# Two of sixteen context transfers issued on ScalarE's queue in a gated cross-attention block on eight cores

## Chip, cores and metric

The kernel runs on the 8 cores of one Trainium2 chip (trn2). Every core works on its own 256 of the 2048 token rows; nothing passes between cores. The metric is the device time in microseconds of the slowest core.

## What is computed

Cut to what matters, with `x` of 2 x 1024 x 2048 and the context of 2 x 2048 x 2048, both float32:

```
q1 = fake_quant(layernorm(x))          # rounded to 256 steps
q2 = fake_quant(ctx)
x  = x + tanh(g_xattn) * (q1 @ q2)
h  = layernorm(x)
base = h @ base_W.T                    # 2048 x 2048
w  = renormalised top-2 of softmax(h @ router_W.T)   # 8 experts
inc = sum over experts of w * ((h @ lora_A) @ lora_B)
x  = x + tanh(g_ffn) * (base + 2 * inc)
```

Each core needs its 256 rows of x (2 MB), the whole context of its batch (16 MB) and the whole of base_W (16 MB).

## The kernel before

The order of every engine's work is written out by hand, engine by engine, in one block for each; engines wait on semaphores.

**Transfers.** All go through SP's queue, in this order: the scalars (3 KB, L341), x in four transfers (L344: two groups of 128 rows, each in two halves of 1024 columns, so 128 rows of 4 KB a transfer), then the context in 16 pieces (L345 to L348). A piece is 512 of 2048 context rows by 512 columns, laid out so that a partition gets 8 KB, 1 MB in all. Five staging buffers (`cst`, CS = 5) hold pieces, so `load_ctx` (L316) waits from piece 5 on until ScalarE has converted piece q - 5 (`cu_ready`). Weight pieces of 0.5 MB are queued behind context pieces 5, 9, 11, 12 and 15 (`W_AFTER`, L55), and the rest of the weights after the context.

**x.** VectorE (DVE) takes the statistics of a row group in four chunks of 512 columns as its halves land (`x_stats`, L502), forms mean and variance, and ScalarE (ACT) gives the root (L385); DVE makes scale and bias of the quantisation (`x_scale`, L511), DVE and ACT convert the group to uint16 and DVE widens it to bf16 (L524, L389, L532). TensorE (PE) transposes it (L813), and ACT and DVE copy it back to SBUF (L394, L536). This is done for group 0 first, then for group 1; in DVE's order all of it stands ahead of the first context piece.

**Context.** For each piece ACT scales it to uint16 (`ctx_to_u16`, L396; instruction at L405), DVE widens it to bf16 (L544) and adds it to a column sum (L554, L558), and PE multiplies it with both row groups (`unit_piece`, L816; instruction at L825, 8 matmuls of 512 columns). In ACT's program the conversion of piece 0 stands behind the work on x. Four pieces make a column block of the first result. After the last piece of a block PE sums its columns (L842); DVE adds the block to x (`x1_block`, L560; L563 and L573) between two context pieces; PE transposes the new x (L864), and ACT and DVE split it in two parts (L418, L655). From piece 7 on PE puts products of the second layer with raw (not yet normalised) x between the pieces (`raw_piece`, L875; L855 to L857), for which DVE makes the low part of the weights (`w_lo`, L635).

**After the context.** The rest is the second layer: PE multiplies weight pieces with the split x, three matmuls for each product, up to the end; DVE adds the results to x (L702) and SP stores them.

The program of ScalarE begins at L378 with a wait for the scalars, the tanh of the two gates (L380, for which its table is loaded) and a square root on a spare cell, so that the next table is loaded (L381). DVE computes some constants from scalars and gates (L706 to L714) before its first statistics of x.

Of the kernel before, what the change touches and what calls it, by code (L numbers as in the profile page):

```python
# [14 lines left out]
P = 128  # L15
# [9 lines left out]
NC = NB * CP  # L25
# [70 lines left out]
def build(nc, x, ctx, wt, ar, lb, scal, out):  # L96
    es = ExitStack()
    with es:
        def at(name, off, shape, dt):
            return nc.alloc_sbuf_tensor_at(name, shape, dt, offset=off)  # L100
# [4 lines left out]
        def sem(name):  # L105
            return es.enter_context(nc.semaphore(name))
# [24 lines left out]
        cst = [at(f"ctx_stage{s}", CST + 8 * KIB * s, [P, PK, NW], F32) for s in range(CS)]  # L131
# [98 lines left out]
        c_in = [sem(f"c_in{s}") for s in range(CS)]  # L230
# [51 lines left out]
        def cols(n):  # L282
            return slice(n * NW, (n + 1) * NW)

        def tok(m):
            return slice(m * P, (m + 1) * P)

        def half(h):
            return slice(h * D // 2, (h + 1) * D // 2)
# [15 lines left out]
        def staged(i):  # L305

            if i < NRAW:
                return wraw[i], w_in[i], 16
            r = (i - NRAW + RING_FIRST) % RING
            return wring[r], w_in[NRAW + r], 16 * ((i - NRAW) // RING + 1)  # L310
# [3 lines left out]
        @block.sync  # L314
        def _(sp):
            def load_ctx(q):  # L316
                if q >= CS:
                    sp.wait_ge(cu_ready, q - CS + 1)
                sp.dma_start(cst[q % CS][:, :, :].rearrange("p k n -> p (k n)"), ctx[q * P:(q + 1) * P, :])\  # L319
                    .then_inc(c_in[q % CS], 16)  # L320

            def load_w(i):
                if i >= NRAW + RING:
                    sp.wait_ge(wl_ready, i - RING + 1)
                elif i >= NRAW:

                    q = NC - RING + i - NRAW
                    sp.wait_ge(pe_unit, M * (q + 1))
                    if q < NC - 1:
                        sp.wait_ge(csum_ready, (CP - 1) * (q // CP) + max(q % CP, 1))  # L330
                    else:
                        sp.wait_ge(col_done, NB)
                to, landed, _ = staged(i)
                sp.dma_start(to[:, :], wt[i * P:(i + 1) * P, :]).then_inc(landed, 16)

            def store(n):
                for m in range(M):
                    sp.wait_ge(c_added, M * n + m + 1)
                    sp.dma_start(out[tok(m), cols(n)], xg[:, m, cols(n)]).then_inc(out_stored, 16)

            sp.dma_start(sc[:, :], scal).then_inc(s_const, 16)  # L341
            for m in range(M):
                for h in range(2):
                    sp.dma_start(xg[:, m, half(h)], x[tok(m), half(h)]).then_inc(x_in[m][h], 16)  # L344
            for q in range(NC):  # L345
                load_ctx(q)
                for i in W_AFTER.get(q, ()):
                    load_w(i)  # L348
            load_w(NRAW)
            sp.wait_ge(cu_ready, NC)  # L350
            sp.dma_start(arr[:, :, :].rearrange("p k n -> p (k n)"), ar).then_inc(ar_in, 16)
            for i in range(NRAW + 1, NP):
                load_w(i)
                if i == NRAW + RING - 1:
                    sp.wait_ge(tc_ready, M)
                    sp.dma_start(lbr[:, :], lb).then_inc(lb_in, 16)
            for n in range(NB - 1):
                store(n)
            store(NB - 1)
            sp.wait_ge(out_stored, 16 * M * NB)  # L360
# [15 lines left out]

        @block.scalar
        def _(act):  # L378
            act.wait_ge(s_const, 16)
            act.activation(th[:, :], sc[:, 4:6], ACT.Tanh).then_inc(s_gate, 1)  # L380
            act.activation(spare[:, :], s1, ACT.Sqrt)  # L381
# [117 lines left out]
        def _(dve):  # L499
# [130 lines left out]
            def w_lo(i):  # L630
                src, _, _ = staged(i)
                dve.wait_ge(wh_ready, i + 1)
                if i >= HL:
                    dve.wait_ge(w_used, i - HL + 1)
                dve.tensor_tensor(wl[i % HL][:, :], src[:, :], wh[i % HL][:, :].bitcast(F32),  # L635
                                  ALU.subtract).then_inc(wl_ready, 1)
# [167 lines left out]
        def _(pe):  # L804
# [70 lines left out]
            def raw_piece(i):  # L875
                _, pp = PIECES[i]
                pe.wait_ge(wl_ready, i + 1)
                for kk in range(WK):
                    k, part = WK * pp + kk, slice(kk * NW, (kk + 1) * NW)
                    for m in range(M):  # L880
                        if k % PK == 0:
                            pe.wait_ge(rl_ready, M * (k // PK) + m + 1)
                        ins = three(bank(0, m), rh[:, k, tok(m)], rl[:, k, tok(m)],
                                    wh[i % HL][:, part], wl[i % HL][:, part], k == 0, False)
                ins.then_inc(w_used, 1)
# [133 lines left out]
```

## Time and profile before

| | |
|---|---|
| median of 3 runs | 179.32 us (179.32 to 179.81) |
| the profiled execution, its own time | 179.14 us |
| its span on the slowest core (core 2) | 177.4 us |
| spans of the eight cores | 175.3 to 177.4 us |
| busy on core 2: PE / DVE / ACT | 85% / 71% / 53% |
| data moved by a core's DMA engines | 40.04 MB, all but 0.12 MB on one queue (q1) |

The profile is of one execution; its views are printed for the slowest core unless another is named. A timeline row gives the start, the time taken (of several merged instructions together), engine, line, operation, output and input, and in square brackets the idle time of the engine just before it with what ended it; a row without brackets had no such idle time. Engines of the DMA are counted as a mean over 16, and a share over 1 means that packets overlapped.

### The profile page before, as it was taken

Reading aid. Unit: us, or ns where it says so; the run is one execution under the profiler, and the core shown is the slowest. Engines: PE = TensorE matmul, PEld = TensorE weight load, DVE = VectorE, ACT = ScalarE, POOL = GpSimd, SP = SyncE. Lnnn points to the kernel's source line nnn. Section 1 sums busy time; section 2 is a strip of 40 time slices with the busy share of each in tenths; the row PEclk is TensorE's granted clock in tenths of the full one; section 3 lists DMA queues with packets and bytes.
Section 4 is the critical chain, followed back from the end, with each engine's and each line's share of the span. In section 5 each row is a group of like instructions: output and inputs, shape, how many; then the busy total and the mean of one; then the engine's idle time right before and its main releaser. Section 6 shows DMA issues by size and latency. Waiting matters only on the chain.

```text
span 177.4 us, 1963 instructions; the slowest of 8 cores (175.3 to 177.4 us)
## 1 busy us (share of the span) xinstructions
PE 151.1 (85%) x723; PEld 112.7 (64%) x728; DVE 126.8 (71%) x190; ACT 93.7 (53%) x83; POOL 1.7 (1%) x13
## 2 busy tenths in 40 slices
PE   0004599857999998999999999999999999999991
PEld 0003354422665673588888888998888888888880
DVE  2279977987979669997899998966968268940011
ACT  6026875687686569645646659790093472220000
POOL 3000000000000000000000000000000000000000
PEclk9999999999999999999888888899998889999999
DMA  4999999999999999599999454660333356320003
GB/s 114 219 279 327 362 333 343 346 344 333 365 334 349 333 349 327 188 296 311 322 330 367 177 194 148 211 218 20 121 115 122 118 189 197 117 88 0 4 0 118
DMA packets 9081, 40.04 MB, mean 226 GB/s; under 512 B 1136, under 2 KB 1136, under 8 KB 6768
## 3 DMA queue, kind: packets, MB, share of 16 engines
q1 hardware_dynamic: 9072, 39.92, 68.0%
q8 instruction: 6, 0.10, 0.2%
q14 instruction: 3, 0.02, 0.0%
HBM read 37.82 MB, written 2.10 MB: 225 GB/s over the span
## 4 chain that ended last, share of the span: by engine, by line
PE 59%; DMA 30%; ACT 4%; SPq 3%; DVE 2%; issue 0%
DMA ctx_stage<-in_ctx 30%; PE acc L855 9%; PE acc L856 9%; PE acc L857 9%; PE sums_psum L857 5%; PE sums_psum L855 5%; PE sums_psum L856 5%; ACT ctx_u L405 4%; PE acc L932 3%; PE aT_psum L855 3%; PE aT_psum L856 3%; PE aT_psum L857 3%; PE acc L825 2%; SPq L319 2%; PE acc L934 1%; SPq L344 1%
## 5 line engine op out<-in xcount | busy, mean ns | idle before, releaser
L405 ACT ACTIVATE ctx_u<-ctx_stage,scalars,constants 128x2048 uint16<-128x2048 f32 x16 | 33.4, 2092 | 13.8 <-DMA ctx_stage<-in_ctx 13.6
L635 DVE TENSOR_TENSOR w_lo<-w_ring,w_hi 128x1024 fp32r<-128x1024 f32 x26 | 31.2, 1221 | 5.5 <-ACT w_hi L413 5.4
L413 ACT ACTIVATE w_hi<-w_ring 128x1024 fp32r<-128x1024 f32 x26 | 26.7, 1051 | 14.7 <-PE acc L857 7.6
L825 PE MATMUL acc<-ctx_quant,aT 128*128 128x512 bf16 x123 | 30.1, 388 | 4.2 <-DVE ctx_quant L544 3.9
L855 PE MATMUL acc<-w_hi,x1cT_hi 128*128 128x512 f32 x64 | 26.3, 411 | 0.0
L856 PE MATMUL acc<-w_lo,x1cT_hi 128*128 128x512 f32 x64 | 26.3, 411 | 0.0
L857 PE MATMUL acc<-w_hi,x1cT_lo 128*128 128x512 f32 x64 | 26.3, 411 | 0.0
L825 PEld LDWEIGHTS acc<-ctx_quant,aT 128*128 128x128 bf16 x128 | 11.8, 99 | 19.6 <-DVE ctx_quant L544 6.0
L813 PE MATMUL aT_psum<-identity_bf,a_rows 128*128 128x128 bf16 x32 | 3.9, 309 | 18.1 <-DVE a_rows L532 18.1
L544 DVE TENSOR_SCALAR ctx_quant<-ctx_u 128x2048 bf16<-128x2048 uint16 x16 | 11.1, 691 | 7.4 <-ACT ctx_u L405 7.3
L813 PEld LDWEIGHTS aT_psum<-identity_bf,a_rows 128*128 128x128 bf16 x32 | 3.1, 139 | 18.7 <-issue 14.0
L855 PEld LDWEIGHTS acc<-w_hi,x1cT_hi 128*128 128x128 f32 x64 | 13.0, 203 | 2.7
L857 PEld LDWEIGHTS acc<-w_hi,x1cT_lo 128*128 128x128 f32 x64 | 13.0, 203 | 2.7
L856 PEld LDWEIGHTS acc<-w_lo,x1cT_hi 128*128 128x128 f32 x64 | 13.0, 203 | 2.7
L702 DVE SCALAR_TENSOR_TENSOR x_rows<-acc,gate_rstd,x_rows 128x512 f32<-128x512 f32 x4 | 3.0, 752 | 14.7 <-PE acc L857 14.7
L855 PE MATMUL sums_psum<-w_hi,x1cT_hi 128*128 128x512 f32 x32 | 13.3, 416 | 0.0
L857 PE MATMUL sums_psum<-w_hi,x1cT_lo 128*128 128x512 f32 x32 | 13.2, 413 | 0.0
L856 PE MATMUL sums_psum<-w_lo,x1cT_hi 128*128 128x512 f32 x32 | 13.2, 412 | 0.0
L855 PE MATMUL aT_psum<-w_hi,x1T_hi 128*128 128x512 f32 x24 | 10.2, 426 | 0.0
L857 PE MATMUL aT_psum<-w_hi,x1T_lo 128*128 128x512 f32 x24 | 9.4, 392 | 0.0
L856 PE MATMUL aT_psum<-w_lo,x1T_hi 128*128 128x512 f32 x24 | 9.4, 390 | 0.0
L558 DVE TENSOR_TENSOR ctx_sums<-ctx_sums,ctx_quant 128x2048 f16<-128x2048 f16 x7 | 8.6, 1225 | 0.2
(157 smaller groups left out, 231.0 us busy)
## 6 DMA issues: line engine op xcount, KB each, us to landing
ctx_stage<-in_ctx SPq DMA_DIRECT2D x16, 1024.0 KB, 15.5
w_ring<-in_wt SPq DMA_DIRECT2D x26, 512.0 KB, 5.1
w_raw<-in_wt SPq DMA_DIRECT2D x6, 512.0 KB, 16.7
x_rows<-in_x SPq DMA_DIRECT2D x4, 512.0 KB, 7.8
out<-x_rows SPq DMA_DIRECT2D x8, 256.0 KB, 2.6
ar_stage<-in_ar SPq DMA_DIRECT2D x1, 1088.0 KB, 7.4
lb_stage<-in_lb SPq DMA_DIRECT2D x1, 1024.0 KB, 11.7
scalars<-in_scal SPq DMA_DIRECT2D x1, 3.0 KB, 2.0
```

Of the source, the lines that this page charges most:

```text
L319: sp.dma_start(cst[q % CS][:, :, :].rearrange("p k n -> p (k n)"), ctx[q * P:(q + 1) * P, :])\
L405: act.activation(ctxu[:, q % QS, :, :], cst[q % CS][:, :, :], ACT.Identity, scale=inv2, bias=z2).then_inc(cu_ready, 1)
L413: act.activation(wh[i % HL][:, :], src[:, :], ACT.Copy).then_inc(wh_ready, 1)
L544: dve.tensor_scalar(ctxq[:, q % QS, :, :], ctxu[:, q % QS, :, :], TOP, -MID, ALU.min, ALU.add)\
L558: dve.tensor_tensor(to, to, ctxq[:, q % QS, :, :], ALU.add).then_inc(csum_ready, 1)
L635: dve.tensor_tensor(wl[i % HL][:, :], src[:, :], wh[i % HL][:, :].bitcast(F32), ALU.subtract).then_inc(wl_ready, 1)
L813: ins = pe.transpose(tpa[:, k, :], anat[m][:, k * P:(k + 1) * P], idb[:, :])
L825: ins = pe.matmul(acc[c % 2][:, m, :], aT[:, k, tok(m)], ctxq[:, q % QS, kk, :], start=(k == 0), stop=(k == K - 1))
L855: pe.matmul(out_, lh_, rh_, start=first, stop=False)
L856: pe.matmul(out_, lh_, rl_, start=False, stop=False)
L857: return pe.matmul(out_, ll_, rh_, start=False, stop=final)
L932: pe.matmul(arp[m][:, 0:2 * AR], ch[:, k, tok(m)], arv[:, k, :, :].rearrange("p s n -> p (s n)"), start=(k == 0), stop=False, skip_group_c ...
```

## The change

SP's loop over the context pieces begins at piece 2. ScalarE issues the transfers of pieces 0 and 1 itself, to the same staging buffers and with the same semaphores, as the first two instructions of its program. Nothing else is changed.

```diff
@@ block.sync
             for m in range(M):
                 for h in range(2):
                     sp.dma_start(xg[:, m, half(h)], x[tok(m), half(h)]).then_inc(x_in[m][h], 16)
-            for q in range(NC):
+            for q in range(2, NC):
                 load_ctx(q)
                 for i in W_AFTER.get(q, ()):
                     load_w(i)
@@ block.scalar
         def _(act):
+            for q in range(2):
+                act.dma_start(cst[q][:, :, :].rearrange("p k n -> p (k n)"), ctx[q * P:(q + 1) * P, :])\
+                    .then_inc(c_in[q], 16)
             act.wait_ge(s_const, 16)
             act.activation(th[:, :], sc[:, 4:6], ACT.Tanh).then_inc(s_gate, 1)
             act.activation(spare[:, :], s1, ACT.Sqrt)
```

## Rows read from the trace of the kernel before

**Rows 1.** The page of the slowest core: its span, and the chain that ended last.

```profile
span 177.4 us, 1963 instructions; the slowest of 8 cores (175.3 to 177.4 us)
...
PE 59%; DMA 30%; ACT 4%; SPq 3%; DVE 2%; issue 0%
```

**Rows 2.** Cores: span and mean granted TensorE clock of cores 2 and 7.

```profile
core 2: 177.4 us, clock 0.950
...
core 7: 177.1 us, clock 0.950
```

**Rows 3.** Timeline of PE on core 7, the last three idle times before the end.

```profile
38.63 1.90 PE L825 MATMUL acc<-ctx_quant,aT 128*128 128x512 bf16 x8 [1.10 <-DVE ctx_quant L544]
41.69 1.90 PE L825 MATMUL acc<-ctx_quant,aT 128*128 128x512 bf16 x8 [1.16 <-DVE ctx_quant L544]
...
64.55 0.50 PE L855 MATMUL aT_psum<-w_hi,x1T_hi 128*128 128x512 f32 x1 [0.48 <-DVE w_lo L635]
```

**Rows 4.** Timeline of DVE on core 7: x, the first block of x1, pieces 6 and 7.

```profile
9.44 1.29 DVE L504 BATCH_NORM_STATS2 bn_chunks_x<-x_rows 128x6 f32<-128x512 f32 x2 [2.42 <-DMA x_rows<-in_x]
...
13.95 0.69 DVE L504 BATCH_NORM_STATS2 bn_chunks_x<-x_rows 128x6 f32<-128x512 f32 x1
...
32.15 1.28 DVE L563 SCALAR_TENSOR_TENSOR x_rows<-sums_psum,constants,x_rows 128x1024 f32<-128x1024 f32 x1 [1.28 <-PE sums_psum L842]
...
37.88 0.69 DVE L544 TENSOR_SCALAR ctx_quant<-ctx_u 128x2048 bf16<-128x2048 uint16 x1
...
40.95 0.68 DVE L544 TENSOR_SCALAR ctx_quant<-ctx_u 128x2048 bf16<-128x2048 uint16 x1
```

**Rows 5.** Timelines of DVE and PE on core 2: piece 6 and piece 15.

```profile
38.07 0.69 DVE L544 TENSOR_SCALAR ctx_quant<-ctx_u 128x2048 bf16<-128x2048 uint16 x1 [0.76 <-ACT ctx_u L405]
...
69.49 1.90 PE L825 MATMUL acc<-ctx_quant,aT 128*128 128x512 bf16 x8 [0.67 <-DVE ctx_quant L544]
```

**Rows 6.** DMA view: packets by size, issues with KB each and us to landing.

```profile
DMA packets 9081, 40.04 MB, mean 226 GB/s; under 512 B 1136, under 2 KB 1136, under 8 KB 6768
...
ctx_stage<-in_ctx SPq DMA_DIRECT2D x16, 1024.0 KB, 15.5
...
x_rows<-in_x SPq DMA_DIRECT2D x4, 512.0 KB, 7.8
```

**Rows 7.** Stretches of core 7; the last three columns are PE clock, DMA share, GB/s.

```profile
0.00:9.44 9.44, 0.00 (x0) 0.00 (x0) 2.35 (x10) 2.97 (x4) 1.73 (x13) 1.00 0.69 171
0.00:10.90 10.90, 0.00 (x0) 0.00 (x0) 3.78 (x13) 2.97 (x4) 1.73 (x13) 1.00 0.76 189
0.00:14.70 14.70, 0.52 (x6) 0.55 (x7) 6.93 (x23) 4.42 (x6) 1.73 (x13) 1.00 0.80 215
0.00:27.00 27.00, 8.73 (x78) 5.63 (x79) 17.30 (x45) 14.58 (x13) 1.73 (x13) 1.00 0.89 275
25.00:45.00 20.00, 17.21 (x95) 8.17 (x94) 15.72 (x21) 14.64 (x10) 0.00 (x0) 1.00 1.00 344
```

**Rows 8.** Timeline of SP, ACT and DVE on core 7, the first 20 us.

```profile
0.80 1.28 ACT L380 ACT_TABLE_LOAD   x1 [0.80 <-PEq L1013]
...
1.23 1.88 SPq L344 DMA_DIRECT2D x_rows<-in_x  x4
2.55 0.20 ACT L380 ACTIVATE gates<-scalars 128x2 f32<-128x2 f32 x1 [0.46 <-DMA scalars<-in_scal]
...
3.15 16.66 SPq L319 DMA_DIRECT2D ctx_stage<-in_ctx  x6
...
5.73 1.29 DVE L504 BATCH_NORM_STATS2 bn_chunks_x<-x_rows 128x6 f32<-128x512 f32 x2 [2.05 <-DMA x_rows<-in_x]
...
17.38 4.06 ACT L405 ACTIVATE ctx_u<-ctx_stage,scalars,constants 128x2048 uint16<-128x2048 f32 x2
```

**Rows 9.** The tile ctx_stage on core 7 (ns), and a timeline row of core 0.

```profile
L319 SPq DMA_DIRECT2D ctx_stage<-in_ctx x16: 327/328/1197, 3.1 to 51.6; - x16
...
7.21 2.55 DVE L504 BATCH_NORM_STATS2 bn_chunks_x<-x_rows 128x6 f32<-128x512 f32 x4 [3.40 <-DMA x_rows<-in_x]
```

## The prediction, made before the changed kernel ran

> **What bounds the kernel now.** I read first the page's chain, then the idle times of PE, then what DVE does ahead of them. The chain [rows 1] says PE 59% and DMA 30%: until some 65 us it runs along the context's transfers, then along PE. That is core 2, the slowest, and its chain is not that of all cores. So I looked on core 7, only 0.3 us shorter [rows 2], for the last time at which PE stood idle. It waits 1.10 us at 38.63 and 1.16 us at 41.69, before pieces 6 and 7, and after that once, 0.48 us at 64.55 [rows 3]; all else is work without a gap. The end is thus the start of piece 7 on PE plus a fixed amount of work, and whoever makes piece 7 late sets the time.
>
> PE's two waits name DVE's widening. DVE's timeline [rows 4] has the widening of pieces 6 and 7, at 37.88 and 40.95, with no idle time ahead: DVE is working through its own list, with no wait for a context transfer. Followed back, that list hangs on the first column block (32.15, idle 1.28 for PE's column sum), that on PE's products of pieces 0 to 3, which start once x is transposed, and that on x's first row group, whose second half lands at 9.44 after 2.42 us of idleness. From there on nothing on this path waits for the context. **On core 7 the arrival of x's first row group sets the end, with no slack but the 0.48 us at 64.55.** Core 2 differs: its DVE waits 0.76 us for ACT, and so for the transfer, before piece 6, and its PE 0.67 us before piece 15 [rows 5]. There x could be 1.4 us later for nothing, and a faster context would help.
>
> **The change, part by part.** *Removed from SP:* two issues, 0.33 to 1.20 us each [rows 9], so pieces 2 to 4 are issued 0.7 to 2.4 us earlier. They stand behind x in the same queue, so this gains nothing. Piece 5 still waits for the conversion of piece 0.
>
> *Added to ACT:* two issues ahead of everything, 0.7 to 2.4 us by the same row. The table load (0.80, 1.28 us) and the tanh (2.55) move back by that [rows 8]; DVE's constants, behind the tanh, are wanted before the first statistics at 5.73, with 2.05 us of idleness there. At the upper end that is 0.3 us too late for the old arrival of x, but the second half, at 9.44, follows 2.42 us of idleness. Cost: nothing, hidden by DVE's wait for x.
>
> *Moved:* 2.10 MB (two pieces of 1024 KB [rows 6]) that stood behind x now run beside it. This is the term that counts. x's first row group is 1.05 MB. By 9.44 core 7 had moved 171 x 9.44 = 1.61 MB, in all 215 x 14.7 = 3.16 MB by 14.7 us, and its steady rate later is 344 GB/s [rows 7]. No row shows two data queues at once, so I bound how late x becomes:
> - If the engines give x half of the bytes, the first group is there when 2.10 MB have moved. At the old pace that is 11.1 us (189 x 10.9 = 2.06 MB): 1.7 us later.
> - If they alternate packet by packet, x loses more: a context row is a packet of 8 KB (1024 KB over 128 rows), one of x 4 KB (512 KB over 128) [rows 6], so both pieces are through when x's first group is: 3.15 MB, which is also the worst that two pieces can do. At the old pace 14.65 us: 5.2 us later. At 344 GB/s from 2.0 us on (the scalars, 3 KB, had landed by 2.55 [rows 8]) it is 11.15 us: 1.7 us later.
> - The lower end: x is not slowed at all, and the pieces come on top: 0. That x lands earlier has no reason in the edit: its issues stay where they are, at 1.23 us [rows 8], and nothing ahead of them is taken away.
>
> So 0 to 5.2 us. I take 3.4, the middle of 1.7 and 5.2: the packet sizes speak for the packet case, and its pace lies between the old one, which the first 9 us held down, and the steady one.
>
> The Trainium skill's DMA: Bandwidth & Descriptors, section "Queues, rings and completion order", says that each engine takes turns between its queues packet by packet; by that alone the packet case holds. Its section "Rules for kernel authors" says that spreading transfers over SP and ACT brings no bandwidth, since all run on the same 16 engines; by that the old pace would hold too, x would be 5.2 us late and the time 183.7 us. No row here shows either.
>
> What this delays: DVE's statistics of group 0, ACT's root, the quantisation, PE's transposes, DVE's work on group 1, then ACT's conversion of piece 0 (17.38 [rows 8]). Group 1 must be there at 13.95 plus the delay [rows 4]; all of x and both pieces, 4.19 MB, are moved by 17.7 us at the old pace (3.16 MB at 14.7, the rest at 344 GB/s), before 13.95 + 5.2 = 19.15, so it adds no wait. Behind the conversion stand piece 5 on SP and all weights behind it. Piece 0 is done at 17.38 + 2.03 = 19.4 us, with 5.2 us at 24.6; what is issued ahead of piece 5, x and five pieces, is 2.10 + 5.24 = 7.34 MB, and core 7 had moved 275 x 27.0 = 7.43 MB by 27 us [rows 7]. The engines do not run dry: no second cost. Early arrival of pieces 0 and 1 is worth nothing, since ACT converts them only after its work on x.
>
> **Sum**, on core 7: 177.1 + 3.4 - 0.48 = 180.0 us of span, against 177.4 of the slowest core before: +2.6. The profiled execution took 179.14 us, the median 179.32: 181.8 and 182.0. A measurement can tell about 0.3% (0.54 us) from no change.
>
> **Rivals.**
> - *x hardly suffers* (no change). The engines carry the pieces in time in which they stood idle: their share over the first 9.44 us is 0.69 and the rate 171 against 344 GB/s [rows 7], so there is room. Up to 0.8 us of delay cost nothing (0.3 to core 2, 0.48 in the gap), up to 1.3 us nothing measurable: 179.3 us. Against it: x had the engines to itself and was slow all the same, and even with half of the bytes x must see 2.10 MB moved by 10.7 us, on every core. Chance 0.17.
> - *x comes earlier on the late cores* (faster). Core 0 took its four chunks of statistics in one go from 7.21 and was done at 9.76, core 7 at 10.73 [rows 4, 9]. If the mix of two address ranges frees whatever held core 7 back, its path gains up to 0.97 us; the context, sooner too, takes core 2's 0.76 us. Then 0.3 us lie between the cores as before, and the time is 179.3 - 0.76 = 178.5 us. It decides at one point: x's second half before 9.44 us on core 7. With half of the bytes that needs 2.10 MB in the 7.4 us from 2.0, 283 GB/s from the first byte on. Chance 0.12.
> - *ACT's queue starts late* (the change does little). If the table load ran ahead of the two issues, they would come 1.28 us later; at 171 GB/s that is 0.22 MB more for x, some 0.6 us less delay, 181.4 us: still slower, held in the forecast's chance.
>
> **The numbers.** Slower by the delay of x: 0.71, with bounds from 177.1 + 1.7 - 0.48 = 178.3 (+0.9, 180.2 us) to 177.1 + 5.2 - 0.48 = 181.8 (+4.4, 183.7 us). To hold 8 in 10 the range takes in no change and the faster case: 178.6 to 183.8; what is left out is a gain beyond the second rival's and a loss on a core later than core 7. Faster by over 0.3% 0.12, within 0.17, slower 0.71.
>
> **What would show it.** Right: x's second half lands at 11 to 15 us on core 7; the first product on PE, the first column block and piece 7 all move by the same amount; ACT converts pieces 0 to 3 back to back; from 42 us on PE is without gaps as before, and the DMA share stays near 1 until then. The step on sharing is wrong if x lands within a microsecond of its old time; the step on the path is wrong if x is late and piece 7 on PE is not, or if PE has new gaps after it. If the DMA rate falls in 24 to 30 us, piece 5 was issued too late after all.

## The result and the profile after

The change made the kernel slower: 185.19 us (median of 4 runs, 184.91 to 185.47) against 179.43 (4 runs, 179.32 to 179.81), a ratio of 1.0279 with a 95% interval from 1.0238 to 1.032. That is +5.8 us where +2.6 was forecast, and above the top of the range, 183.8. The profiled execution took 184.91 us; its slowest core is now core 1. In the first set of experiments below, one die showed a lower granted clock than the other in nearly every execution of every kernel, the one before among them, so those are told by their traces and medians, without a ratio; there the cores of the die at the higher clock moved alike, from a median span of 172.9 us before to 178.9, 175.2, 179.1 and 177.6 in the order of the text.

The page of the kernel after (slowest core): the span, the shares of the chain that ended last, the two DMA queues that carry data (packets, MB, share of the engines' time), and the issues of ACT's pieces and of x, with the median us from issue to landing at the end.

```profile
span 182.9 us, 1968 instructions; the slowest of 8 cores (180.6 to 182.9 us)
...
PE 78%; DVE 11%; DMA 7%; issue 1%; SPq 0%; ACT 0%; DVEq 0%; ACTq 0%
...
q1 hardware_dynamic: 8784, 37.82, 63.9%
q10 hardware_dynamic: 288, 2.10, 3.7%
...
ctx_stage<-in_ctx ACTq DMA_DIRECT2D x2, 1024.0 KB, 9.1
x_rows<-in_x SPq DMA_DIRECT2D x4, 512.0 KB, 13.7
```

The edit does what it says: 2.10 MB travel on a second queue. Against [rows 6], x took 13.7 us from issue to landing in place of 7.8. The chain of the slowest core, which before was 30% DMA on core 2 [rows 1], is now 7% DMA on core 1. The chain in order of time on core 1 (start, us, what) shows which transfer that is:

```profile
1.71 13.45 DMA x_rows<-in_x
15.18 1.30 DVE bn_chunks_x L507 x2
```

It is x alone, 13.45 us that begin at 1.71: 7.4% of 182.9. No context transfer stands on the chain; behind x it runs along DVE and PE to the end. On core 7 the chain before already began the same way, with a shorter wait:

```profile
1.70 7.72 DMA x_rows<-in_x
```

The clock is not part of it: the cores view gives core 7 a mean granted clock of 0.951, 0.950 before [rows 2].

```profile
core 1: 182.9 us, clock 0.942
...
core 7: 181.6 us, clock 0.951
```

Timeline of DVE on core 7, the lines that answer to [rows 4] (line numbers are 3 higher after the change):

```profile
11.55 1.28 DVE L507 BATCH_NORM_STATS2 bn_chunks_x<-x_rows 128x6 f32<-128x512 f32 x2 [6.00 <-DMA x_rows<-in_x]
15.36 1.29 DVE L507 BATCH_NORM_STATS2 bn_chunks_x<-x_rows 128x6 f32<-128x512 f32 x2 [2.52 <-DMA x_rows<-in_x]
...
19.87 0.69 DVE L507 BATCH_NORM_STATS2 bn_chunks_x<-x_rows 128x6 f32<-128x512 f32 x1
...
37.76 1.28 DVE L566 SCALAR_TENSOR_TENSOR x_rows<-sums_psum,constants,x_rows 128x1024 f32<-128x1024 f32 x1 [1.46 <-PE sums_psum L845]
...
43.49 0.69 DVE L547 TENSOR_SCALAR ctx_quant<-ctx_u 128x2048 bf16<-128x2048 uint16 x1
...
46.55 0.68 DVE L547 TENSOR_SCALAR ctx_quant<-ctx_u 128x2048 bf16<-128x2048 uint16 x1
```

The first half of x's first row group was used at 5.73 us before and is at 11.55 now; the second half went from 9.44 to 15.36: 5.92 us. Then read down: the first column block 32.15 to 37.76 (+5.61), pieces 6 and 7 37.88 to 43.49 and 40.95 to 46.55 (+5.61, +5.60). One shift, made in the first 16 us, is carried through but for 0.31 us. These go where DVE waits for PE's first column sum; the row before and the row after:

```profile
26.08 0.28 DVE L540 TENSOR_SCALAR row_terms<-sums_psum,constants 128x2 f32<-128x2 f32 x1 [1.28 <-PE sums_psum L831]
```

```profile
31.69 0.28 DVE L543 TENSOR_SCALAR row_terms<-sums_psum,constants 128x2 f32<-128x2 f32 x1 [0.97 <-PE sums_psum L834]
```

PE on core 7 shows the same, with the same two idle times as [rows 3]; the third, 0.48 us at 64.55, is gone:

```profile
44.24 1.90 PE L828 MATMUL acc<-ctx_quant,aT 128*128 128x512 bf16 x8 [1.10 <-DVE ctx_quant L547]
47.30 1.90 PE L828 MATMUL acc<-ctx_quant,aT 128*128 128x512 bf16 x8 [1.16 <-DVE ctx_quant L547]
```

Stretches of core 7 (us of PE, weight loads, DVE, ACT and POOL, then PE clock, DMA share and GB/s):

```profile
0.00:9.44 9.44, 0.00 (x0) 0.00 (x0) 1.07 (x8) 2.97 (x4) 1.73 (x13) 1.00 0.71 217
0.00:15.36 15.36, 0.00 (x0) 0.00 (x0) 2.35 (x10) 2.97 (x4) 1.73 (x13) 1.00 0.81 244
...
26.00:28.00 2.00, 1.85 (x17) 1.59 (x18) 1.97 (x4) 2.00 (x2) 0.00 (x0) 1.00 0.55 139
```

The engines were not slower: to 9.44 us they moved 217 GB/s, 171 before [rows 7]. They moved other bytes. When x's first group was complete, 244 x 15.36 = 3.75 MB had gone through; before it was 171 x 9.44 = 1.61 MB. The difference, 2.14 MB, is the two pieces (2.10 MB). The DMA view of core 7 from 0 to 15.36 us, by queue (packets, MB, share; q10 is ACT's, q1 SP's), says so directly:

```profile
q10 hardware_dynamic: 288, 2.10, 45.0%
q1 hardware_dynamic: 589, 1.65, 36.3%
```

All of ACT's pieces were through, and SP's queue had moved the 1.6 MB that it had moved before when x was complete. The last row of the stretches shows a dip that [rows 7] does not have (344 GB/s over 25 to 45 us); its weight is tested below.

Timeline of ACT and of the queues on core 7, beside [rows 8]:

```profile
0.80 0.89 ACTq L380 DMA_DIRECT2D ctx_stage<-in_ctx  x2
1.24 2.99 SPq L344 DMA_DIRECT2D x_rows<-in_x  x4
1.73 1.28 ACT L383 ACT_TABLE_LOAD   x1 [1.73 <-PEq L1016]
4.41 0.20 ACT L383 ACTIVATE gates<-scalars 128x2 f32<-128x2 f32 x1 [1.40 <-DMA scalars<-in_scal]
...
23.30 8.04 ACT L408 ACTIVATE ctx_u<-ctx_stage,scalars,constants 128x2048 uint16<-128x2048 f32 x4
```

ACT's issues take 0.89 us and push the table load from 0.80 to 1.73. The tanh moves from 2.55 to 4.41, now for the scalars, which lie on SP's queue and land later as well. None of it matters: DVE waits for x until 11.55. Pieces 0 to 3 are converted back to back from 23.30, so the early arrival of 0 and 1 buys nothing.

### The profile page after: what moved, and what is told of

Same layout as the page of the kernel before. It is cut to its first block, busy times and chain, and to the rows that moved or that the text cites. A ratio compares the mean times of both kernels' runs of the same rounds, so it can differ in the third digit from the quotient of the medians.

```text
span 182.9 us, 1968 instructions; the slowest of 8 cores (180.6 to 182.9 us)
## 1 busy us (share of the span) xinstructions
PE 152.5 (83%) x728; PEld 113.9 (62%) x728; DVE 126.4 (69%) x190; ACT 93.3 (51%) x83; POOL 1.7 (1%) x13
## 4 chain that ended last, share of the span: by engine, by line
PE 78%; DVE 11%; DMA 7%; issue 1%; SPq 0%; ACT 0%; DVEq 0%; ACTq 0%
PE acc L828 13%; PE acc L858 9%; PE acc L860 9%; PE acc L859 9%; DMA x_rows<-in_x 7%; PE aT_psum L860 5%; PE aT_psum L858 5%; PE aT_psum L859 5%; PE sums_psum L858 5%; PE sums_psum L859 5%; PE sums_psum L860 5%; PE acc L935 4%; DVE bn_chunks_x L507 2%; PE sums_psum L845 2%; DVE x_u L527 1%
## 5 line engine op out<-in xcount | busy, mean ns | idle before, releaser
L408 ACT ACTIVATE ctx_u<-ctx_stage,scalars,constants 128x2048 uint16<-128x2048 f32 x16 | 32.8, 2088 | 6.6 <-DMA ctx_stage<-in_ctx 6.6
L828 PE MATMUL acc<-ctx_quant,aT 128*128 128x512 bf16 x128 | 31.3, 394 | 2.3 <-DVE ctx_quant L547 2.3
L705 DVE SCALAR_TENSOR_TENSOR x_rows<-acc,gate_rstd,x_rows 128x512 f32<-128x512 f32 x4 | 3.0, 751 | 14.7 <-PE acc L860 14.7
L507 DVE BATCH_NORM_STATS2 bn_chunks_x<-x_rows 128x6 f32<-128x512 f32 x8 | 5.1, 684 | 7.1 <-DMA x_rows<-in_x 7.1
## 6 DMA issues: line engine op xcount, KB each, us to landing
x_rows<-in_x SPq DMA_DIRECT2D x4, 512.0 KB, 13.7
```

The lines of the kernel that those rows point to most:

```text
L408: act.activation(ctxu[:, q % QS, :, :], cst[q % CS][:, :, :], ACT.Identity, scale=inv2, bias=z2).then_inc(cu_ready, 1)
L507: link(dve.bn_stats(st[:, m, 6 * c:6 * c + 6], xg[:, m, cols(c)]), wait=False)
L828: ins = pe.matmul(acc[c % 2][:, m, :], aT[:, k, tok(m)], ctxq[:, q % QS, kk, :], start=(k == 0), stop=(k == K - 1))
```

## The experiments

The theory after the result: **x's first group lands when all bytes that go ahead of it or beside it are through, and its lateness passes to the end.** Rivals: the second queue itself costs time (turns taken, the late scalars, the table); the dip at 26 us, from the late issue of piece 5, is part of the price; the transfer's row size, not its size, makes x slow. Three sets ran, each on one chip, with its own times of the kernel before: medians of 179.97, 179.82 and 182.0 us.

**The same bytes without a second queue** (from the kernel before):

```diff
             sp.dma_start(sc[:, :], scal).then_inc(s_const, 16)
+            for q in range(2):
+                load_ctx(q)
             for m in range(M):
...
-            for q in range(NC):
+            for q in range(2, NC):
                 load_ctx(q)
```

> No second queue: SP issues pieces 0 and 1 ahead of x on its own queue, ACT issues nothing. Theory: what matters is the bytes moved ahead of x; before, 1.61 MB had moved when 1.05 MB of x was complete, so with 2.10 MB ahead x's second half lands when about 3.7 MB have moved, 15 to 16 us, and the time is 184 to 186.5 us, as with the change. Rival (second queue costs by itself): x costs little, 179 to 181 us.

Measured: 185.18 us (184.08 to 185.72) against 179.97, +5.2. DVE on core 7, then the stretch to the second half of x (its chunks run in one go, the third from 16.06):

```profile
14.79 2.55 DVE L506 BATCH_NORM_STATS2 bn_chunks_x<-x_rows 128x6 f32<-128x512 f32 x4 [11.19 <-DMA x_rows<-in_x]
```

```profile
0.00:16.06 16.06, 0.00 (x0) 0.00 (x0) 2.33 (x11) 2.97 (x4) 1.73 (x13) 1.00 0.81 231
```

With no transfer on ACT's queue, x's group is complete when at most 231 x 16.06 = 3.71 MB have moved, and piece 7 on PE starts at 48.05. Bytes and time are as expected. ACT, its table and the second queue are thus not needed for the loss: the two pieces ahead of x are enough.

**One piece, and three pieces, on ACT's queue** (from the kernel after):

```diff
-            for q in range(2, NC):
+            for q in range(1, NC):
                 load_ctx(q)
...
-            for q in range(2):
+            for q in range(1):
                 act.dma_start(cst[q][:, :, :].rearrange("p k n -> p (k n)"), ctx[q * P:(q + 1) * P, :])\
```

> ACT issues piece 0 alone; piece 1 is SP's again, behind x. Theory: half the bytes, half the delay: x's second half lands near 12.5 us, some 3 us late, time 182 to 183 us. Rival (the second queue or the late scalars cost, whatever the bytes): 184.5 to 185.5 us.

> ACT issues pieces 0, 1 and 2 ahead of everything. Theory (every byte on ACT's queue goes ahead of x's first group): the group is complete when 1.5 + 3.15 = 4.6 to 4.9 MB have moved, 17 to 19 us, piece 7 on PE starts 2.5 to 3.5 us later than with the change, time 187 to 189 us. Rival (x gets a fixed share of the engines, so further pieces come behind it): as the change, 184 to 185.5 us.

One piece: 181.4 us (180.38 to 187.67) against 179.97, +1.4. Three pieces (3 in both places): 189.65 us against 182.0 on that chip, 1.0393 (1.0313 to 1.0473). The stretches to the second half of x on core 7, with one piece and then with three:

```profile
0.00:10.76 10.76, 0.00 (x0) 0.00 (x0) 2.35 (x10) 2.97 (x4) 1.73 (x13) 1.00 0.82 247
```

```profile
0.00:17.27 17.27, 0.00 (x0) 0.00 (x0) 2.35 (x11) 2.97 (x4) 1.73 (x13) 1.00 0.88 268
```

| pieces on ACT's queue | x's second half, core 7 | MB moved by then | of these on SP's / ACT's queue | piece 7 on PE, core 7 | kernel against before |
|---|---|---|---|---|---|
| 0 (before) | 9.44 us | 1.61 | 1.61 / 0 | 41.69 us | |
| 1 | 10.76 us | 2.66 | 1.60 / 1.05 | 43.33 us | +1.4 us |
| 2 (after) | 15.36 us | 3.75 | 1.65 / 2.10 | 47.30 us | +5.8 us |
| 3 | 17.27 us | 4.63 | 1.49 / 3.15 | 49.46 us | +7.7 us |

Each piece is 1.05 MB and adds 1.05, 1.09 and 0.88 MB. In bytes the theory holds: on core 7 SP's queue moves 1.5 to 1.65 MB until x is complete, and whatever ACT has queued comes on top, whole, with three pieces too. In time the first piece is cheaper than expected, 10.76 us and +1.4 where 12.5 us and 182 to 183 had been forecast: it rides partly in capacity that stood idle (247 GB/s to 10.76 us against 189 to 10.9 before [rows 7]). With three pieces x came in the expected range, and piece 7 on PE moved 2.16 us beyond the change, a little less than the 2.5 to 3.5 expected. The last column then follows piece 7 on PE within some 0.3 us (+1.64, +5.61, +7.77).

**ACT's issues held until x has landed** (from the kernel after):

```diff
-            for q in range(2):
-                act.dma_start(cst[q][:, :, :].rearrange("p k n -> p (k n)"), ctx[q * P:(q + 1) * P, :])\
-                    .then_inc(c_in[q], 16)
             act.wait_ge(s_const, 16)
...
             act.activation(spare[:, :], s1, ACT.Sqrt)
+            act.wait_ge(x_in[0][0], 16)
+            act.wait_ge(x_in[0][1], 16)
+            for q in range(2):
+                act.dma_start(cst[q][:, :, :].rearrange("p k n -> p (k n)"), ctx[q * P:(q + 1) * P, :])\
+                    .then_inc(c_in[q], 16)
```

> ACT still issues pieces 0 and 1 on its own queue, but only once x's first row group has landed (a wait behind its two gate instructions). Theory (x's late arrival sets the end): x's second half lands as in the kernel before, near 9.4 us on core 7, piece 7 on PE starts near 41.7, time 179.0 to 180.2 us. Rival (the second queue costs by itself, or ACT's issues do): time stays at 183 us or more although x is early.

Measured: 185.02 us (183.02 to 186.83) against 179.97. Timeline of core 7:

```profile
9.45 1.28 DVE L509 BATCH_NORM_STATS2 bn_chunks_x<-x_rows 128x6 f32<-128x512 f32 x2 [2.22 <-DMA x_rows<-in_x]
9.51 0.86 ACTq L385 DMA_DIRECT2D ctx_stage<-in_ctx  x2
...
21.67 2.09 ACT L410 ACTIVATE ctx_u<-ctx_stage,scalars,constants 128x2048 uint16<-128x2048 f32 x1 [4.20 <-DMA ctx_stage<-in_ctx]
...
28.19 8.05 ACT L410 ACTIVATE ctx_u<-ctx_stage,scalars,constants 128x2048 uint16<-128x2048 f32 x4 [4.43 <-DMA ctx_stage<-in_ctx]
```

x is back at its old time, 9.45, as the theory wants; the kernel's time is not, and that expectation missed. Pieces 0 and 1, issued at 9.51, now compete with x's second group and with pieces 2 to 4, which SP had already queued. ACT needs piece 0 first and waits 4.20 us for it, then 4.43 us for piece 1. So this run shows that x's lateness comes and goes with the early bytes, but it does not price the second queue: a new wait took the place of the old one. The next run asks for that price in another way.

**A second queue without extra bytes** (from the kernel before): ACT issues the second half of x's first group itself, and SP leaves it out.

```diff
-            for m in range(M):
-                for h in range(2):
-                    sp.dma_start(xg[:, m, half(h)], x[tok(m), half(h)]).then_inc(x_in[m][h], 16)
+            for m, h in ((0, 0), (1, 0), (1, 1)):
+                sp.dma_start(xg[:, m, half(h)], x[tok(m), half(h)]).then_inc(x_in[m][h], 16)
...
+            act.dma_start(xg[:, 0, half(1)], x[tok(0), half(1)]).then_inc(x_in[0][1], 16)
             act.wait_ge(s_const, 16)
```

> The kernel before, but with the second half of x's first row group issued by ACT as its first instruction and all else on SP as before. Theory: the same bytes go ahead of the group's end, it is complete when 1.4 to 1.6 MB have moved, near 9 us, and the time is that of the kernel before within 0.7 us. Rival (two queues raise the pace of the first microseconds): complete near 7 to 8 us on every core, 0.5 to 1.5 us faster than before.

Measured: 182.24 us against 182.0, 0.9983 (0.9941 to 1.0026), the time that the theory expected. On core 7 the group's four chunks run in one go from 8.36 to 10.83 us; before, they were done at 9.44 + 1.29 = 10.73. A second queue by itself brings nothing and costs nothing that can be measured here.

**Smaller packets on ACT's queue** (from the kernel after): each of the two pieces in 2 transfers of 4 KB rows, then in 4 of 2 KB rows.

```diff
-                act.dma_start(cst[q][:, :, :].rearrange("p k n -> p (k n)"), ctx[q * P:(q + 1) * P, :])\
-                    .then_inc(c_in[q], 16)
+                whole = cst[q][:, :, :].rearrange("p k n -> p (k n)")
+                for j in range(2):
+                    act.dma_start(whole[:, 1024 * j:1024 * (j + 1)], ctx[q * P:(q + 1) * P, 1024 * j:1024 * (j + 1)])\
+                        .then_inc(c_in[q], 16)
...
-                act.wait_ge(c_in[q % CS], 16 * (q // CS + 1))
+                act.wait_ge(c_in[q % CS], 16 * (q // CS + 1) + (16 if q % CS < 2 else 0))
```

> As the change, but each of the two pieces is issued in two halves, so that a packet is 4 KB like x's instead of 8 KB. If the engines alternate packet by packet, x gets half of the bytes instead of a third: its first group is complete when about 2.1 + 0.56 = 2.7 MB have moved, near 13 us, time 182 to 183 us. If they share by bytes, or the older queue goes first, nothing changes: 184.5 to 185.5 us.

> As the change, but each of the two pieces is issued in four quarters, packets of 2 KB against x's 4 KB. If the two queues alternate packet by packet, x gets two thirds of the bytes and its first group is complete when 2.1 to 2.5 MB have moved, 10.5 to 12.5 us, time 181 to 182.5 us. If ACT's pieces go through ahead of x whatever their packets, it is 3.5 to 3.8 MB and 184 to 185.5 us.

With 4 KB: 184.56 us (183.34 to 185.15) against 179.97; with 2 KB: 193.64 us against 182.0, 1.0612 (1.0534 to 1.069). The stretches to the second half of x on core 7, 4 KB and then 2 KB:

```profile
0.00:15.71 15.71, 0.00 (x0) 0.00 (x0) 2.35 (x11) 2.97 (x4) 1.73 (x13) 1.00 0.79 202
```

```profile
0.00:11.70 11.70, 0.00 (x0) 0.00 (x0) 2.44 (x10) 2.97 (x4) 1.73 (x13) 1.00 0.71 185
```

x's group was complete at 3.75 MB with 8 KB packets on the other queue, at 3.17 MB with 4 KB and at 2.16 MB with 2 KB: the smaller the packets beside it, the larger x's share. The same stretches by queue, 4 KB and then 2 KB:

```profile
q10 hardware_dynamic: 486, 1.79, 51.6%
q1 hardware_dynamic: 514, 1.38, 27.6%
```

```profile
q10 hardware_dynamic: 468, 0.86, 42.1%
q1 hardware_dynamic: 495, 1.31, 29.1%
```

In both runs ACT's queue still held packets, and the two queues had moved nearly the same number, 486 beside 514 and 468 beside 495; over all eight cores ACT's number was 0.89 to 0.95 of SP's. So they were served nearly packet for packet, and the bytes followed the packet size.

The expected times were missed in both. With 4 KB the bytes fell less than to the 2.7 MB expected, and the rate fell as well, to 202 GB/s, so that on core 7 x came no sooner (15.71). With 2 KB x came at 11.70, as expected, but ACT's own pieces starved. The timelines of ACT and then of PE on core 7 show it:

```profile
34.50 10.04 ACT L410 ACTIVATE ctx_u<-ctx_stage,scalars,constants 128x2048 uint16<-128x2048 f32 x5 [9.29 <-DMA ctx_stage<-in_ctx]
```

```profile
37.45 6.81 PE L830 MATMUL acc<-ctx_quant,aT 128*128 128x512 bf16 x24 [6.00 <-DVE ctx_quant L549]
```

ACT stands 9.29 us for piece 1, PE 6.00 us behind it, and the kernel is slower than with rows of 8 KB. (The eight issues hold ACT for 5.76 us, and the constants behind them, but DVE still waits 0.68 us for x after these.) With these two sizes the loss moves from one transfer to the other; it does not go away.

**Is the dip at 26 us part of the price?** (from the kernel after) ACT converts pieces 0 and 1 ahead of its work on x, so that piece 5 can be issued early.

```diff
             act.wait_ge(s_id, 9)
+            act.wait_ge(s_cst, 1)
+            for q in range(2):
+                ctx_to_u16(q)
             std(0)
...
             for q in range(NC):
-                ctx_to_u16(q)
+                if q >= 2:
+                    ctx_to_u16(q)
```

> As the change, but ACT converts pieces 0 and 1 before its work on x, since it stands idle then; so their staging buffers come free early and pieces 5 and 6 are issued some 10 us sooner. Theory (the path from x sets the end): the dip of the DMA share at 26 to 28 us is gone, but the time is that of the change within 0.7 us. Rival (piece 5 issued too late costs): 1 to 2 us faster than the change.

> The changed kernel itself, as a control beside the others of this call: 5 to 6 us slower than the kernel before on the same chip, x's first group complete when 3.5 to 3.8 MB have moved.

The kernel after, run again beside it, took 184.06 us (182.94 to 185.0), 1.0283 (1.0181 to 1.0384) against 179.82; with the early conversion it was 184.8 (184.0 to 185.2). The stretch of the dip on core 7, first in the kernel after, then with the early conversion:

```profile
26.00:28.00 2.00, 1.22 (x10) 0.96 (x11) 1.93 (x5) 2.00 (x3) 0.00 (x0) 1.00 0.10 41
```

```profile
26.00:28.00 2.00, 1.85 (x17) 1.56 (x16) 1.97 (x4) 1.72 (x2) 0.00 (x0) 1.00 1.08 369
```

The dip is filled, 369 GB/s in place of 41, and piece 7 starts on PE at 47.56 against 47.46. Filling the dip gave no time, so it is no part of the price that these runs can show. (x was there 0.75 us sooner on core 7 with the early conversion, 15.34 against 16.09; the wait for PE's first column sum, 1.33 us against 0.42, took that back.)

**Can x be made earlier?** Two tries from the kernel before: SP holds x's second group until the first half of group 0 has landed; and each row group in one transfer of 8 KB rows.

```diff
             for m in range(M):
+                if m == 1:
+                    sp.wait_ge(x_in[0][0], 16)
                 for h in range(2):
```

```diff
-                for h in range(2):
-                    sp.dma_start(xg[:, m, half(h)], x[tok(m), half(h)]).then_inc(x_in[m][h], 16)
+                sp.dma_start(xg[:, m, :], x[tok(m), :]).then_inc(x_in[m][0], 16)
...
-                dve.wait_ge(x_in[m][c // 2], 16)
+                dve.wait_ge(x_in[m][0], 16)
```

> The kernel before with one wait more on SP: x's second group (and so the context behind it) is issued only when the first half of the first group has landed. In the kernel before 1.4 to 1.6 MB had moved when the first 1.05 MB were complete; that run-ahead should shrink. Theory (x's first group sets the end): it is complete 0.5 to 1.4 us earlier and the time falls by 0.3 to 1 us. Rival (the context's stream sets the end): the stream starts later and the time rises by 0.5 to 1.5 us.

> The kernel before with x's row groups as one transfer of whole rows each, 8 KB a packet instead of 4 KB at a pitch of 8 KB. If the slow pace of the first 9 us (near 170 GB/s on core 7) comes from the half rows, the first group is complete near 6 to 7 us and the time falls by 1 us or more, although the statistics can no longer start on a half. If not, it is complete near 9 us, the statistics of both halves follow it, and the time rises by 0.5 to 1.3 us.

Held: 181.18 us (179.66 to 183.69) against 179.82, 1.0043 (0.991 to 1.0176), no clear difference; the gain expected by the theory did not come. On core 7 the second half of group 0 is used at 8.14 us, 1.3 us sooner, with 171 x 8.14 = 1.39 MB moved in place of 1.61; but core 0 then waits for group 1, and core 7's PE, in its own timeline, for the context:

```profile
13.72 0.69 DVE L506 BATCH_NORM_STATS2 bn_chunks_x<-x_rows 128x6 f32<-128x512 f32 x1 [0.81 <-DMA x_rows<-in_x]
```

```profile
41.55 5.34 PE L827 MATMUL acc<-ctx_quant,aT 128*128 128x512 bf16 x16 [2.94 <-DVE ctx_quant L546]
```

The gain for x is real and is given back, since everything behind it on SP's queue moves too. Whole rows: 180.04 us (178.97 to 193.73) against 179.82, no clear difference. The group's row on core 7, and the stretch to it with whole rows and in the kernel before:

```profile
8.29 2.48 DVE L503 BATCH_NORM_STATS2 bn_chunks_x<-x_rows 128x6 f32<-128x512 f32 x4 [4.34 <-DMA x_rows<-in_x]
```

```profile
0.00:8.29 8.29, 0.00 (x0) 0.00 (x0) 1.06 (x8) 2.97 (x4) 1.73 (x13) 1.00 0.73 199
```

```profile
0.00:8.29 8.29, 0.00 (x0) 0.00 (x0) 2.35 (x10) 2.97 (x4) 1.73 (x13) 1.00 0.64 138
```

The group was complete at 8.29 us on core 7, 1.15 us sooner than before, at a faster pace (199 GB/s against 138), though not at the 6 to 7 us that half rows as the cause were to give. But all four chunks now wait for it, so the statistics end at 10.77 us, 10.73 before. Rows of 4 KB may thus be a part of what makes x's first 9 us slow; one execution of each kernel does not settle it. No version here is shown to beat the kernel before.

## Why the prediction was off, step by step

- **What sets the end** (x's first row group, 0.48 us of slack on core 7): held, nearly. Of x's 5.92 us of delay 0.31 went in DVE's wait for PE's first column sum, a slack that the prediction left out, and piece 7 on PE moved by 5.61. From there to the end core 7 took 134.3 us (181.6 - 47.30) against 135.4 (177.1 - 41.69). The gap of 0.48 is among the latter and is gone; the other 0.6 us stay unexplained. No new gap appeared.
- **The delay of x, 3.4 us out of 0 to 5.2: the step that failed**, in its size. "3.15 MB, which is also the worst that two pieces can do" counted x's first group (1.05) and the two pieces (2.10), as if nothing else moved. But [rows 7] already showed, and the prediction itself worked it out, that 1.61 MB had moved when the 1.05 MB were complete: 0.56 MB of what stands behind x in SP's queue had moved by then too. No row tells whether they passed x's last byte or moved between it and the semaphore; the sum is the same. With them the packet case is 1.61 + 2.10 = 3.71 MB; 3.75 was measured, 1.65 on SP's queue and 2.10 on ACT's. At the old pace (3.16 MB by 14.7 us, then 344 GB/s) that is 16.3 us, a delay of 6.9; the actual pace, 244 GB/s, made 5.92. So the upper bound was too low, and the value taken, the middle, was too low by 2.5 us: the pieces went ahead of x to their last byte, as the packet case had it.
- **The packet case over the even split:** right (3.75, 3.17 and 2.16 MB with packets of 8, 4 and 2 KB). The Trainium skill's DMA: Bandwidth & Descriptors, section "Queues, rings and completion order", has each engine taking turns between its queues packet by packet. The traces agree: while both queues held work, 486 packets had moved beside 514, and 468 beside 495.
- **The old pace over the steady one:** between them. By 9.44 us 217 GB/s flowed, 171 before, but not 344. The Trainium skill's DMA: Bandwidth & Descriptors, section "Rules for kernel authors", says that spreading transfers over SP and ACT brings no bandwidth. The times agree with it for x over two queues (0.9983), and with both pieces ahead of x on SP's queue alone core 7 had moved 207 GB/s by 9.44 us, near the 217 of two queues. The price drawn from it, 183.7 us, fell short through the same 3.15 MB.
- **Core 7 as the measure of the rest:** the prediction left out "a loss on a core later than core 7". Core 1, as long as core 7 before (177.1 us), has its second half of x at 15.18 us and its piece 7 at 47.69 against 41.88, +5.81, and it ends at 182.9, +5.8. Core 0, early before [rows 9], lost more of x: its statistics of the group end at 16.46 in place of 9.76. On every core they now end between 15.62 and 17.07 us, before between 9.76 and 10.73. How much of that reaches the end differs: core 4 has x 5.03 us later, but its piece 7 only 3.18 (42.88 to 46.06) and its end 3.6.
- **ACT's issues, the late table, tanh and scalars at nothing:** held; DVE waits 6.00 us for x where the constants would have been wanted.
- **Group 1 of x in time:** held; at 19.87 there is no wait.
- **"The engines do not run dry":** missed, without a price. Piece 5 was issued only at about 25.4 us on core 7, and the time from issue to data had been left out; the engines fell to 139 GB/s at 26 to 28 us. Filling the dip gave no time.
- **Early pieces worth nothing:** held; ACT converts four in one go only from 23.30 us.

The sum with the right term: 177.1 + 5.9 - 0.48 = 182.5 us on core 7, where 181.6 was measured (the 0.31 and the unexplained 0.6 us lie between), and core 1 at 182.9. The rival that x hardly suffers had its bandwidth (171 to 217 GB/s) but not its conclusion: the room was filled with context, not with x.

What stays open: what holds the first 9 us to 171 GB/s on core 7 (whole rows raised the pace, but left the end of x's statistics where it was), why the cores pass on x's delay in unequal parts, and whether ACT's queue has a small price that the interval of 0.9941 to 1.0026 hides.

## What to carry to other kernels

Moving a bulk transfer to another queue puts it beside what it used to stand behind: before calling that parallel, ask which transfer the first dependent instruction waits for, and count every byte that may now pass it. Read the bytes that had moved when the urgent transfer was complete from the trace of before, not from its own size, and add the moved bytes to that. A transfer that arrives early is worth nothing when its consumer is held by the one it delayed.

## What the runs showed that was not expected

- A transfer completes well after its own bytes would allow: 1.05 MB of x were complete only when 1.61 MB had moved on core 7, and 1.39 MB when SP held back what followed.
- Two queues that both hold work move nearly equal numbers of packets (486 beside 514, 468 beside 495), so the one with larger packets takes the larger share of the bytes, and one with small packets can starve: with 2 KB packets, ACT's piece 1, issued in the first microseconds, was there for ACT only at 34.50 us, with 4 KB and 8 KB packets on the other queue.
- The cores' early arrivals differ without a difference in their programs: before, the second half of x was there at 9.44 us on core 7, while core 0 took all four chunks in one go from 7.21 [rows 9].
